# One matmul for the key and query attribute parts, and a reordered batch pipeline, in a graph attention kernel

**Profile.** One profiled execution on the slowest core, in us unless ns is written; L12 is line 12 of the kernel. 1 busy time (PEld: TensorE's weight loads), 2 busy tenths in 40 slices (PEclk: granted clock), 3 DMA queues, 4 the chain that ended last, 5 costly groups with the idle time before them and its releaser, 6 DMA issues. The chain is left out here.

```text
span 1497.9 us, 32151 instructions
## 1 busy us (share of the span) xinstructions
PE 1238.6 (83%) x8383; PEld 952.0 (64%) x8384; DVE 1059.2 (71%) x2954; ACT 681.9 (46%) x1738; POOL 878.9 (59%) x864
## 2 busy tenths in 40 slices
PE   5387877787787777189999999999999987489998
PEld 4276656666666555057777777777776765367776
DVE  8466665666566655257887888787788777788993
ACT  0032222222222222177777777777777773233332
POOL 0057777777777777576777777777777761000000
PEclk9985555555655565589999999999999999699999
DMA  9701101110111011365556656656656694401002
GB/s 380 202 20 34 34 28 33 34 34 29 34 34 34 28 34 34 99 168 155 161 163 169 162 159 173 169 154 171 169 154 168 169 127 50 149 1 44 0 0 86
DMA packets 118987, 151.55 MB, mean 101 GB/s; under 512 B 73942, under 2 KB 94502, under 8 KB 118694
## 3 DMA queue, kind: packets, MB, share of 16 engines
q0 software_dynamic: 41216, 100.18, 24.8%
q1 hardware_dynamic: 73998, 46.86, 11.2%
q10 hardware_dynamic: 3736, 4.06, 0.8%
HBM read 117.05 MB, written 33.93 MB: 101 GB/s over the span
## 5 line engine op out<-in xcount | busy, mean ns | idle before, releaser
L788 POOL DMA_INDIRECT kv<-kv_rows,rec x448 | 477.7, 1066 | 151.4 <-issue 140.7
L400 POOL DMA_INDIRECT edge_records<-record,slot x392 | 396.3, 1011 | 137.7 <-issue 131.6
L1064 PE MATMUL ps_z<-weighted,onehot 128*128 128x272 f32 x896 | 239.1, 405 | 0.6 <-DVE weighted L1030 0.6
L1064 PEld LDWEIGHTS ps_z<-weighted,onehot 128*128 128x128 f32 x896 | 160.7, 192 | 32.2 <-issue 4.0
L570 PEld LDWEIGHTS ps_a<-running,low_rows 128*128 128x128 f32 x784 | 146.6, 283 | 34.1 <-issue 33.8
L570 PE MATMUL ps_a<-running,low_rows 128*128 128x25 f32 x784 | 144.5, 343 | 9.7 <-issue 9.6
L823 ACT ACTIVATE distance<-iota_row,rec 128x128 f32<-128x128 f32 x448 | 142.1, 396 | 0.0
L1030 DVE TENSOR_TENSOR weighted<-kv,weights 128x1024 f32<-128x1024 f32 x112 | 136.2, 1216 | 2.3 <-ACT weights L864 2.3
L1142 PE MATMUL ps_q<-q_sb,node_rows 128*128 x1344 | 134.6, 222 | 0.0
L560 PE MATMUL ps_a<-ident_bf,low_b 128*128 128x128 bf16 x392 | 94.5, 289 | 47.1 <-DVE same_before L497 47.1
L1010 DVE TENSOR_TENSOR product<-keys,ps_q 128x512 f32<-128x512 f32 x112 | 76.5, 683 | 67.9 <-PE ps_q L1142 66.5
(11 more groups left out here) (222 smaller groups left out, 2310.6 us busy)
## 6 DMA issues: line engine op xcount, KB each, us to landing
edge_records<-empty SPq DMA_DIRECT2D x16, 840.0 KB, 22.4
rec<-edge_records SPq DMA_DIRECT2D x28, 480.0 KB, 5.5
kv<-kv_rows,rec POOLq DMA_INDIRECT x448, 3.2
edge_records<-record,slot POOLq DMA_INDIRECT x392, 2.2
kv_rows<-kv_out SPq DMA_DIRECT2D x25, 192.0 KB
x_sb<-in_x_dram ACTq DMA_DIRECT2D x1, 3072.0 KB
attr_sb<-in_edge_attr_dram SPq DMA_DIRECT2D x1, 2646.0 KB
x_again<-in_x_dram SPq DMA_DIRECT2D x4, 640.0 KB, 4.9
```

The lines of the kernel that those rows point to most:

```text
L400: nc.gpsimd.indirect_dma_start(out=records, out_offset=bass.IndirectOffsetOnAxis(ap=slot[:, u, k:k + 1], axis=0), in_=record[:, u, k, :], ...
L788: nc.gpsimd.indirect_dma_start(out=kv[:, u, t, :], out_offset=None, in_=kv_rows, in_offset=bass.IndirectOffsetOnAxis(ap=rec[:, u, t, DST:D ...
L1064: last = nc.tensor.matmul(P_z[2 * (bz % 2) + k][0:BN, 0:ACCW], onehot[:, pz, bz * BATCH + 2 * k + t], weighted[:, bz % 2, 2 * k + t].rearr ...
```

**Old kernel.**

- time, median of 3 runs: 1497.31 us (1495.47 to 1497.4)
- profiled execution: time, span: 1499.65 us, 1497.9 us
- TensorE matmul busy: 1238.6 us (83%)
- TensorE weight load busy: 952.0 us (64%)
- VectorE busy: 1059.2 us (71%)
- ScalarE busy: 681.9 us (46%)
- GpSimd busy: 878.9 us (59%)
- GpSimd gathers of kv, x448: 620.8 to 1243.0 us, 477.7 us busy
- granted TensorE clock, mean of the span: 0.83
- TensorE busy from 900 to 1000 us: 97.0 us
- GpSimd from 700 to 1200 us: gathers, busy, idle for issue, idle for a DMA: 363, 389.8 us, 109.7 us, 0.9 us
- one chunk on TensorE: its ps_max transposes; those of the next chunk: 902.98, 924.89 us
- its first step, from those to the next step's attribute transposes: 902.98 to 909.27 us
- its second step, from there to the ps_max work of the third: 909.27 to 915.67 us

**Computes.**

```python
# N = 3125 nodes of 256, E = 50000 edges, 16 heads of 8 (q, k) and 16 (v), 18 attributes
qkv = layernorm(x) @ Wqkv + bqkv
qe = q[src] * 8**-0.5 + (edge_attr @ Wq_rpe + bq_rpe)
ke = k[dst] + (edge_attr @ Wk_rpe + bk_rpe)
compat = einsum('ehd,ehd->eh', qe, ke)
attn = segment_softmax(compat, src)
x = x + segment_sum(v[dst] * attn, src)
h = layernorm(x); w = h @ wr + br             # router; the top half is kept
x = x + h + scatter(kept, (gelu(h @ w1 + b1) @ w2 + b2) * w)
```

**Patch.** The two `P_q` and `P_k` banks become two pairs of banks, `P_qk[0]` and `P_qk[1]`, used by alternating batches; for each tile the query side and the key side lie next to each other. One matmul of 256 columns per tile puts both attribute parts there. In a step TensorE now makes the keys of the batch two ahead (before: one ahead), as the last thing of the step. ScalarE first copies keys and node rows of the batch one ahead, then makes the one-hot matrix of the batch two ahead, then copies its attribute rows. The keys' identity matmul is split in two, one for each bank. `P_z` goes from four banks to two, and the second addition to `acc` moves ahead of the reduction (in the second step of a chunk, ahead of the maxima).

```diff
--- before.py
+++ after.py
@@ -654,10 +654,15 @@
         weights = sb("weights", [128, SC, HEADS])
         weighted = sb("weighted", [128, 2, BATCH, HEADS, VD])
 
-        P_rows, P_q, P_k, P_max = ps("ps_rows"), ps("ps_q"), ps("ps_k"), ps("ps_max")
+        P_rows, P_max = ps("ps_rows"), ps("ps_max")
+        P_qk = [ctx.enter_context(nc.psum_tensor(f"ps_qk{i}", [128, 1024], F32)) for i in range(2)]
+
+        def side(half, which, tiles=slice(0, BATCH)):
+            return P_qk[half][:].rearrange("p (t s d) -> p t s d", t=BATCH, s=2)[:, tiles, which]
+
         P_parts = P_rows[0:KS, 0:BATCH * 64].bitcast(BF16)
         P_nodes = P_rows[0:BN, 0:BATCH * 64].bitcast(BF16)
-        P_z = [ps(f"ps_z{k}") for k in range(BATCH)]
+        P_z = [ps(f"ps_z{k}") for k in range(2)]
 
         weights_in = sem("weights_in")
         wpart_step = sem("wpart_step")
@@ -816,14 +821,17 @@
 
                 B, g, rg, pg, bb = batch(n, cyc, p, b, 1)
                 if exists(B):
-                    act.wait_ge(records_in[pg], rg * 16 + 16)
-
-                    act.wait_ge(sums_ready, B * BATCH + BATCH)
-                    for t in range(BATCH):
-                        last = nc.scalar.activation(distance[:, t], iota[:, 0:BN], ACT.Abs, scale=-1.0, bias=rec[:, pg, bb * BATCH + t, LOW:LOW + 1])
-                    last.then_inc(distance_ready, 1)
-                    act.wait_ge(distance_ready, B + 1)
-                    nc.scalar.activation(onehot[:, pg, bb * BATCH:(bb + 1) * BATCH], distance[:], ACT.Relu, scale=-1.0, bias=ones[:, 0:1]).then_inc(onehot_ready, 1)
+                    act.wait_ge(k_ready, B + 1)
+                    if not isinstance(B, int) or B > 0:
+                        act.wait_ge(product_ready, B)
+                    nc.scalar.activation(keys[:, bb % 2].rearrange("p (t d) -> p t d", d=QK), side(bb % 2, 1), ACT.Copy).then_inc(keys_ready, 1)
+                    act.wait_ge(node_transposed, B + 1)
+
+                    act.wait_ge(q_ready, B + 1)
+                    if bb == 0:
+                        act.wait_ge(rescaled, g + 1)
+                        nc.scalar.activation(first_node[:, pg:pg + 1], P_nodes[:, 0:1], ACT.Copy)
+                    nc.scalar.activation(node_rows[:, bb % 2], P_nodes[:], ACT.Copy).then_inc(node_rows_ready, 1)
                 if b == 0 and exists(m, NSC):
 
                     act.wait_ge(rows_transposed, m + 3)
@@ -836,22 +844,19 @@
                     nc.scalar.activation(pen[:], table[:, bass.ds(m, 1)].rearrange("h a t k -> h (a t) k"), ACT.Copy).then_inc(pen_ready, 1)
                 B, g, rg, pg, bb = batch(n, cyc, p, b, 2)
                 if exists(B):
+                    act.wait_ge(records_in[pg], rg * 16 + 16)
+
+                    act.wait_ge(sums_ready, B * BATCH + BATCH)
+                    for t in range(BATCH):
+                        last = nc.scalar.activation(distance[:, t], iota[:, 0:BN], ACT.Abs, scale=-1.0, bias=rec[:, pg, bb * BATCH + t, LOW:LOW + 1])
+                    last.then_inc(distance_ready, 1)
+                    act.wait_ge(distance_ready, B + 1)
+                    nc.scalar.activation(onehot[:, pg, bb * BATCH:(bb + 1) * BATCH], distance[:], ACT.Relu, scale=-1.0, bias=ones[:, 0:1]).then_inc(onehot_ready, 1)
+                if exists(B):
                     act.wait_ge(attr_transposed, B + 1)
-                    act.wait_ge(q_ready, B + 1)
+                    if not isinstance(B, int) or B > 1:
+                        act.wait_ge(k_ready, B - 1)
                     nc.scalar.activation(attr_rows[:, bb % 2], P_parts[:], ACT.Copy).then_inc(attr_rows_ready, 1)
-                B, g, rg, pg, bb = batch(n, cyc, p, b, 1)
-                if exists(B):
-                    act.wait_ge(k_ready, B + 1)
-                    if not isinstance(B, int) or B > 0:
-                        act.wait_ge(product_ready, B)
-                    nc.scalar.activation(keys[:, bb % 2], P_k[:], ACT.Copy).then_inc(keys_ready, 1)
-                    act.wait_ge(node_transposed, B + 1)
-
-                    act.wait_ge(q_ready, B + 1)
-                    if bb == 0:
-                        act.wait_ge(rescaled, g + 1)
-                        nc.scalar.activation(first_node[:, pg:pg + 1], P_nodes[:, 0:1], ACT.Copy)
-                    nc.scalar.activation(node_rows[:, bb % 2], P_nodes[:], ACT.Copy).then_inc(node_rows_ready, 1)
                 if b == 1 and exists(m, NSC):
                     act.wait_ge(shifted_ready, m + 2)
                     act.wait_ge(weights_transposed, m + 1)
@@ -995,19 +1000,23 @@
                         a = acc[:, bass.ds(regs[2 * k], 1), :].rearrange("p a d -> p (a d)")
                         dve.wait_ge(added, Z * BATCH + (2 * k + 2 * BATCH))
                         dve.wait_ge(sums_ready, Z * BATCH + (RING * SC + 2 * k + 2))
-                        nc.vector.tensor_tensor(a, a, P_z[2 * (bz % 2) + k][0:BN, 0:ACCW], ALU.add).then_inc(added, 2)
+                        nc.vector.tensor_tensor(a, a, P_z[k][0:BN, 0:ACCW], ALU.add).then_inc(added, 2)
 
                 if exists(Z):
                     regs = buckets(DVE_ENGINE, Z * BATCH, BATCH)
                     dve.wait_ge(acc_rescaled, gz + 1)
                 add_sums(0)
                 if b == 1 and maxima:
+                    add_sums(1)
                     full_maxima(m)
                 if exists(B):
                     dve.wait_ge(keys_ready, B + 2)
                     dve.wait_ge(q_ready, B + 3)
                     dve.wait_ge(score_ready, B + (NBATCH + 1))
-                    nc.vector.tensor_tensor(product[:], keys[:, bb % 2], P_q[:], ALU.mult).then_inc(product_ready, 1)
+                    nc.vector.tensor_tensor(product[:].rearrange("p (t d) -> p t d", d=QK), keys[:, bb % 2].rearrange("p (t d) -> p t d", d=QK),
+                                            side(bb % 2, 0), ALU.mult).then_inc(product_ready, 1)
+                if not (b == 1 and maxima):
+                    add_sums(1)
                 if b == 0 and maxima:
                     scan_forward(m)
                 if exists(B):
@@ -1020,7 +1029,6 @@
                 if b == 0 and maxima:
                     scan_backward(m)
                     part_values(m)
-                add_sums(1)
                 if b == 1 and maxima:
                     factors(m)
                 if exists(V):
@@ -1059,9 +1067,9 @@
                         pe.wait_ge(den_ready, Z + 2)
                         for k in tiles:
 
-                            pe.wait_ge(added, Z * BATCH + (2 * k + 2))
+                            pe.wait_ge(added, Z * BATCH + (2 * k + 2 + BATCH))
                             for t in range(2):
-                                last = nc.tensor.matmul(P_z[2 * (bz % 2) + k][0:BN, 0:ACCW], onehot[:, pz, bz * BATCH + 2 * k + t],
+                                last = nc.tensor.matmul(P_z[k][0:BN, 0:ACCW], onehot[:, pz, bz * BATCH + 2 * k + t],
                                                         weighted[:, bz % 2, 2 * k + t].rearrange("p h d -> p (h d)"), start=t == 0, stop=t == 1)
                             last.then_inc(sums_ready, 2)
 
@@ -1084,63 +1092,59 @@
                     nc.tensor.matmul(P_max[0:BN, 0:HEADS], ones[0:HEADS, 0:BN], factor[:], start=True, stop=True).then_inc(factor_spread, 1)
                 B, g, rg, pg, bb = batch(n, cyc, p, b, 1)
                 A, ga, ra, pa, ba = batch(n, cyc, p, b, 2)
+                if exists(B):
+                    pe.wait_ge(onehot_ready, B + 1)
+                    pe.wait_ge(attr_rows_ready, B + 2)
+                    for k in range(BATCH):
+                        last = nc.tensor.transpose(P_nodes[:, k * 128:(k + 1) * 128], onehot[:, pg, bb * BATCH + k].bitcast(BF16)[:, 1::2], ident_b[:])
+                    last.then_inc(node_transposed, 1)
+                if b == 1 and exists(m, NSC):
+                    pe.wait_ge(max_step, m * MAX_STEPS + 7)
+                    nc.tensor.matmul(P_max[:, 2 * PARTS:4 * PARTS], heads_wide[:].rearrange("h k g -> h (k g)"), carry_heads[:].rearrange("h j k -> h (j k)"), start=True, stop=True).then_inc(carry_spread, 1)
+                sums(range(0, 1))
                 if exists(A):
                     pe.wait_ge(records_in[pa], ra * 16 + 16)
-
-                    pe.wait_ge(node_rows_ready, A + 1)
-                    pe.wait_ge(attr_rows_ready, A + 1)
+                    pe.wait_ge(node_rows_ready, A + 2)
                     for k in range(BATCH):
                         last = nc.tensor.transpose(P_parts[:, k * 128:(k + 1) * 128], parts[:, pa, ba * BATCH + k], ident_b[:])
                     last.then_inc(attr_transposed, 1)
-                if b == 1 and exists(m, NSC):
-                    pe.wait_ge(max_step, m * MAX_STEPS + 7)
-                    nc.tensor.matmul(P_max[:, 2 * PARTS:4 * PARTS], heads_wide[:].rearrange("h k g -> h (k g)"), carry_heads[:].rearrange("h j k -> h (j k)"), start=True, stop=True).then_inc(carry_spread, 1)
-                if exists(B):
```

(56 more changed lines are left out.)

**Estimate beforehand.** It took a ScalarE and TensorE loop without overlap to bound plain steps; the chunk's steps summed to about 23.7 us, 1.6 more, 43 us over 27 chunks, start and tail perhaps giving back 2: 1538 us, range 1495 to 1565.

**Effect.** New time over old: 1.071, so slower.

The changed kernel takes 1602.94 us (median of 4 runs, 1601.36 to 1606.69) against 1497.36 us: ratio 1.071, interval 1.069 to 1.073, so 105.6 us slower. The profiled execution took 1603.12 us, with a span of 1601.4 us against 1497.9. From the first chunk's ps_max transposes to the last chunk's, TensorE took 601.8 us before (656.31 to 1258.14) and 697.2 us now (662.83 to 1360.00): 95.3 us of the 103.5 between the two spans. Another 6.5 us were lost ahead of the first chunk's, 1.6 behind the last's.

A forecast was written before the change was run, and what follows sets the result against it.

The forecast's parts named there:

- its term for this second step: Second step of a chunk: query and key matmuls stand behind exp, about 6.7 us.
- TensorE's columns: TensorE in the attention stage: columns stay the same; per batch only four weight loads of about 0.1 us go.
- The third and fourth step: Plain steps of a chunk: about 5.1 us by a loop without overlap, against about 4.7 before.
- The predicted loop: ScalarE and TensorE: keys, node_rows, distance, onehot, attr_rows, attribute part, keys' matmuls follow without overlap, about 5.1 us.
- The first step: First step of a chunk: ps_max work ahead of node transposes, 0.65 us of score copies in the loop; about 6.7 us.
- ps_max work: First step of a chunk: 0.92 us that now stands ahead of the node transposes.
- Start and tail of the stage: Both ends of the attention stage: may give back 2 us.
- The route by which it might have been faster: Node transposes' attr_rows wait (26.2 us) goes, ScalarE's copies overlap, TensorE sets pace: about 1465 us; chance of faster 0.17.
- its four steps: Attention stage: the sum of a chunk's steps, given as about 23.7 us, 1.6 more than before.
- 5.53 us a batch: Attention stage of the kernel before: 91 batches of four tiles in 497.7 us, 22.1 us per chunk.

**Why the prediction was wrong.**

It forecast a slower kernel, 1538 us, and the kernel took 1602.9 us against 1497.4: the direction held and the size was off by a factor of 2.6 (105.6 us instead of 41).

A chunk of 16 tiles takes four steps, and its maxima and exponentials fall into the second. **The main cause** is this second step, which grew from 6.4 to 9.0 us, 2.6 of the chunk's 3.9 us, 27 times over. The 12 query matmuls, both attribute parts and the keys now stand behind TensorE's wait for the exponentials, where before the keys and their attribute part were done ahead of it and only half of the sums and the queries with theirs came behind. With the exponentials' transposes moved behind the queries and nothing else changed in the new kernel, it took 1542.4 us instead of 1602.9; the step took 6.3 us.

The step of the prediction that failed is its term for this second step: it said that the query and key matmuls would stand behind the exponentials, but gave the step 6.7 us where 9.0 were measured. Over 27 chunks these 2.3 us are about 63, nearly the whole miss of 65 us. Three things in it were mis-sized or missing:

**When the exponentials come.** Their transposes start 4.6 us into the step, 3.8 before. The second addition to `acc` and its wait stand ahead of the maxima; the prediction did not count them. This part of the change alone (sums in two banks, additions moved forward), put on the kernel before, took 1513.7 us against 1501.7 (12 us).

**What the queries cost.** The prediction took TensorE's columns to be the same, which they are, and so the time. Each query matmul reads a node block whose address comes from a register, and has an address instruction of 46 ns ahead of it on TensorE's sequencer. By the view of one line's instructions (durations in ns, then first and last start), for the second step of the changed kernel, the same step with the queries ahead of the wait, and a third step of the kernel before:

```profile
L1124 PEldq FUSED_REGOPS  x12: 46/46/46, 936.5 to 937.9; - x12
...
L1124 PE MATMUL ps_qk<-q_sb,node_rows x12: 227/228/228, 936.6 to 938.0; 128*128 x12
```

```profile
L1119 PEldq FUSED_REGOPS  x12: 46/46/46, 909.1 to 910.5; - x12
...
L1119 PE MATMUL ps_qk<-q_sb,node_rows x12: 219/219/219, 910.1 to 910.7; 128*128 x12
```

```profile
L1142 PEldq FUSED_REGOPS  x12: 46/46/46, 918.7 to 920.1; - x12
...
L1142 PE MATMUL ps_q<-q_sb,node_rows x12: 217/218/219, 919.5 to 920.3; 128*128 x12
```

The twelve address instructions take 1.4 us from first to last in all three, 0.127 us apart. Where they start 0.8 to 1.0 us ahead of the first matmul, behind other work of TensorE, the matmuls run 0.057 us apart (12 in 0.7 us; before, 16 in 0.91 with the attribute parts between them). With a lead of 0.4 us, in the fourth step of the changed kernel, the 12 take 1.25 us. Where they start with the matmuls, right after a wait, the 12 take 1.53 us. Before, four sum matmuls (0.94 us) stood between the exponentials and the queries and gave some lead (16 matmuls in 1.36 us in that step); now nothing does. With the query matmuls at fixed addresses (the choice of the node block left out) the 12 took 0.67 us and the kernel 1541.5 us. The Trainium skill, "TensorE: Matmul & The Clock Gate", section "Wait — 56ns, not 53.3ns?", has two rates: about 56 ns between warm matmuls of 128 columns, which the trace bears out (0.057 us), and about 62 ns of sequencer work per matmul with hardware decode off, which no run here shows by itself. An estimate from that page and the trace's 46 ns would be 46 + 62 = 108 ns per query; the trace has 127, with a weight load in each, and that decides.

**The clock.** In six of ten consecutive chunks TensorE's granted clock fell to half (1.2 GHz) near the end of the queries of this step, after a wait of 0.4 us for an addition, one of 1.1 us for the exponentials, and the slow queries. One such chunk on TensorE:

```profile
960.98 0.44 PE L1115 MATMUL ps_max<-ident,weight_rows 128*128 128x128 f32 x2 [1.12 <-ACT weight_rows L864]
...
964.04 1.91 PE L1145 MATMUL ps_qk<-kv,ident 128*128 128x256 f32 x4
```

The four key matmuls spanned 1.91 us instead of 1.03, and such a chunk was 26.5 us instead of 25.1. That is 0.9 us a chunk on average, an estimate of some 24 us in all. None of ten chunks of the kernel before was below 1.00, and the prediction had no such term. With the query matmuls at fixed addresses both waits remained and the clock stayed at 1.00; so it did with the sums' part put on the kernel before, with a wait of 1.06 us for the exponentials. With attr_rows copied ahead of the one-hot matrix, the wait for the exponentials was 1.94 us and the one for the addition 0.66, and the clock fell in each of ten chunks. So these two waits don't bring the half clock by themselves: it needed the slow queries behind them too.

**The third and fourth step** were given 5.1 us for a loop on ScalarE and TensorE: keys, node_rows, one-hot matrix, attr_rows, key matmuls, keys. They measured 5.3. The number is near by luck, for another path sets it: attr_rows is ready 0.26 us before TensorE needs it, and with attr_rows copied ahead of the one-hot matrix these steps stayed at 5.3 us. In the fourth step the path goes from the keys over node_rows, whose copy the attribute transposes wait for, to the sums and the slow queries (1.25 us); in the third it is TensorE's own work. That the wait for node_rows binds in the fourth is read from the trace and was not tried by itself. The predicted loop is the limit right behind: with the queries ahead of the exponentials' transposes and at fixed addresses, the fourth step became 5.1 us and TensorE waited 0.23 us for attr_rows, and with the copy moved in all steps but the second as well it became 4.7. The limits are nearly equal, so lifting one shows little.

**The first step** was given 6.7 us and took 6.3, as before. Here the predicted loop did set the pace: TensorE waited 0.16 us for attr_rows, and with attr_rows copied first the step took 6.1. But of the 0.9 us of ps_max work some 0.4 ran beside the keys copy, and the prediction added it in full. Start and tail of the stage, which were to give back 2 us, cost 8.

The prediction's arithmetic has two slips that change nothing: its four steps add up to 23.6 us and not 23.7, and 5.53 us a batch is 497.7 over the 90 intervals between 91 batches.

What is left, in order: 1602.9 us; 1542.4 with the queries ahead of the wait; 1530.6 with fixed addresses too; 1514.0 with attr_rows ahead of the one-hot matrix too, 14 us over the kernel before, which took 1499.7 beside it. These 14 us were not taken apart: in that last kernel the third step is still 5.3 us against 4.7, with a wait of 0.4 us for an addition. The order is not the only way to the first 60 us: fixed addresses alone took 61 us away. Either change makes the same 12 queries fast (1.53 to about 0.7 us) and ends the half clock, so the two savings overlap and don't add up.

The route by which it might have been faster, the vanished wait for attr_rows, was real (26.2 us of waiting from 700 to 1200 us, gone), but no step got shorter by it. The wide matmul itself wasn't tried apart from the order; it streams as many columns as the two that it replaces.

**What to carry to other kernels.**

Once per round the in-order engine that sets the pace waits for a chain through the others. Look at what stands ahead of that wait and what behind it before moving anything by a batch: work moved behind it counted in full here, and 12 matmuls put in front of it were worth 60 us. Count instructions on the sequencer as well as columns on the array: in this kernel, matmuls with an address from a register took 0.7 us with other work of the engine ahead of them and 1.53 right after a wait. When several limits lie within a few per cent of each other, remove them together before you conclude from one.

**What the hardware showed beyond that.**

TensorE's granted clock fell in a loop with little idle time: from 700 to 1200 us the changed kernel's TensorE was busy for 457.5 us, its clock averaged 0.94 in six of ten chunks, and no wait of its matmuls was over 1.12 us in the chunks shown. What decides between two chunks with the same waits, of which one falls to 1.2 GHz and the other stays at 2.4, was not tested.

In the kernel before, a gather that GpSimd starts while VectorE is in the multiplication `weighted` (1.22 us) is held up until near its end, and then takes about its usual 0.95 us: started at 917.91 beside a multiplication from 917.54 to 918.76, it lasted 1.67 us, to 919.58. From 700 to 1200 us 68 gathers started inside such a multiplication, and every one ended 0.8 to 0.9 us behind its end. One that starts 0.03 us ahead of the multiplication (900.47 against 900.50) lasted 0.95 us. Spans on GpSimd are rough, and some gathers outside these multiplications were longer than 1 us too. None of this set the pace of the chunks: from 700 to 1200 us no wait of TensorE for a gather appears, before or after.
